# Expert tiles of a mixture-of-experts layer: loaded in four partition groups and turned by VectorE in 32 by 32 blocks

## The chip, the cores and the metric

The kernel runs on one core of a Trainium2 chip, as one launch. The metric is the time of an execution on the device in microseconds (us), as the median of several runs. The kernel is written out by hand: every instruction stands in the list of its engine, in the order of the source, and engines wait for each other through semaphores.

## What is computed

A graph layer (two attention convolutions over 206,250 edges, normalisation, residual) is followed by a feed-forward layer with eight experts, of which every node takes two. Only the second one is touched here. Cut to that part, the reference reads:

```python
N, D, H, E, TOP_K = 6250, 256, 1024, 8, 2
h = layernorm(x)
logits = h @ Wg + bg
top_w, top_i = top_k(logits, TOP_K)
w = dense(softmax(top_w), top_i)                     # [N, E], two non-zero entries in a row
out = 0
for e in range(E):
    out = out + w[:, e:e+1] * (gelu(h @ W1[e] + b1[e]) @ W2[e] + b2[e])
x = x + out
```

Everything is float32.

## The kernel before

The first three quarters of the program (to about 2360 us) make the graph layer, choose the experts and write every node's normalised row twice into the DRAM table `placed`, sorted by expert. A row of `placed` has 260 numbers (`ROWP`): 256 features, the node's number, its two weights and its first expert. The rest of the program is the expert stage, and the change lies there, with one edit in the loads ahead of it.

**The expert stage.** `placed` is cut into `SLOTS` = 105 tiles of 128 rows; each tile belongs to one expert, whose number is read from `reg` while the program runs. All eight experts' weights lie in SBUF: `w1s` and `w2s`. For tile t:

- SyncE (SP) loads the tile's 128 rows into `xs[:, s, :]`, s = t mod 2, one row in a partition, 1040 bytes each (L788, L795). There are two buffers. `tile_after` waits until TensorE has turned tile t (`tile_turned`) and until VectorE has taken node number and weights of tile t (`row_ids_copied`), and then loads tile t+2.
- TensorE turns the tile (`turn`, L1383): two transposes of 128 by 128 into the PSUM bank `ps4`. VectorE copies the result to `xsT[:, s]` (`turned`, L2159).
- VectorE copies the first-layer weights of the tile's expert, in two halves of 512 hidden units, to `w1_cur` (`take_weights`, L2166), and the bias (`take_bias`, L2170). `w1_cur` is a single buffer, so each half waits until the tile before has used it (`hidden_half_ready`).
- TensorE multiplies (`up`, L1392): 16 products of 128 by 128 by 128, which the trace shows as 32 instructions. ScalarE applies bias and gelu (L1243). TensorE multiplies with the second layer (`down`, L1398), 16 instructions in the trace, into `ps5`.
- VectorE takes the node numbers and weights of the next tile (`weights_of`, L2174 to L2180), adds `b2`, multiplies with the row's weight (L2207, L2209), and GpSimd adds the rows to the output in DRAM (L956).

**The order.** Each engine has a loop of its own over the tiles. TensorE's `one_tile(t)` is `up(t+1)`, `turn(t+2)`, `down(t)`. VectorE's `one_answer(t)` is:

```python
for h in range(2):
    hold(dve, 4, hidden_half_ready, ...)      # up(t+1) has used this half
    take_weights(h, e)                        # the weights of tile t+2
turned(s, t + 3)                              # L2159: ps4 -> xsT, tile t+2
hold(dve, 4, gelu_ready, t + 1)
take_bias(s, e)
hold(dve, 4, tile_loaded[1 - s], ...)
weights_of(1 - s, ...)                        # tile t+1; its last step but one raises row_ids_copied
...                                           # answer of tile t, once down(t) has ended
```

`hold` is a wait; inside a loop it also counts a spare semaphore up. The first load, turn and `up` stand ahead of the loops.

**The weights' loads.** `up_in(e)` (L720) brings expert e's first-layer weights in one DMA of 1 MB, `down_in(e)` (L723) the second-layer weights. SP issues them between the graph layer's own loads and stores, from about 2150 to 2340 us; VectorE and TensorE wait for all of them (`expert_weights_loaded`) when the expert stage begins.

Of the kernel before, what the change touches and what calls it, by code (L numbers as in the profile page):

```python
# [24 lines left out]
ALU = mybir.AluOpType  # L25
# [3 lines left out]
P = 128  # L29
N = 6250  # L30
D = 256
# [24 lines left out]
NEX = 8  # L56
HID = 1024
KD = D // P
# [15 lines left out]
ROWP = D + 4  # L74
# [25 lines left out]
LEVEL_ORDER = (0, LEV - 1, *range(1, LEV - 1))  # L100
STRETCHES = ((0, 5), (5, 9), (9, 13), (13, 17))
FIX_B = 7

assert SLOTS % 2 == 1 and FIX_B + 1 < PE0 - 1
assert NBLK * BLK == E and NG * GRP == NT and (NB + NA) % NS == 1 and sum(CO) == J1 and max(CO) * 2 * ROWS <= J * ROWS
# [7 lines left out]
def build(nc, x, src, dst, W0, as0, ad0, b0, W1, as1, ad1, b1, gamma, beta, Wg, bg, eW1, eb1, eW2, eb2, out):  # L113
    ctx = ExitStack()
    with ctx:
# [3 lines left out]
        def sem(name):  # L119
            return ctx.enter_context(nc.semaphore(name))  # L120
# [14 lines left out]
        placed = dram("placed", [NEX * REG + P + 2 * P, ROWP])  # L135
# [13 lines left out]
        AR = sb("AR", [P, AW])  # L149
# [16 lines left out]
        at = FB + PARTS * part_size - NT * D  # L166
# [3 lines left out]
        ident = sb("ident", [P, P])  # L170
# [166 lines left out]
        row_ids_copied = sem("row_ids_copied")  # L337
# [2 lines left out]
        tokens_placed = [sem(f"tokens_placed{i}") for i in range(4)]  # L340
        expert_weights_loaded = sem("expert_weights_loaded")
        tile_loaded = [sem("tile_loaded_a"), sem("tile_loaded_b")]
        tile_turned = sem("tile_turned")
        tile_turned_copied = sem("tile_turned_copied")
        hidden_half_ready = sem("hidden_half_ready")
        w1_half_ready = sem("w1_half_ready")
# [5 lines left out]
        def hold(eng, which, s, value):  # L352

            eng.wait_ge(s, value)
            if not isinstance(value, int):
                eng.sem_inc(held[which], 1)
# [72 lines left out]
        def exists(t):  # L429

            return not isinstance(t, int) or t < SLOTS

        V = nc.vector
# [108 lines left out]
        at = J * ROWS + 5 * GD  # L542
# [13 lines left out]
        w1s = AR[:, 0:NEX * KD * HID].rearrange("p (e k h) -> p e k h", e=NEX, k=KD)  # L556
        w2s = AR[:, NEX * KD * HID:2 * NEX * KD * HID].rearrange("p (e m d) -> p e m d", e=NEX, m=MH)
        at = 2 * NEX * KD * HID
        xs = AR[:, at:at + 2 * ROWP].rearrange("p (s d) -> p s d", s=2)
        at += 2 * ROWP  # L560
        xsT = AR[:, at:at + 2 * D].rearrange("p (s k t) -> p s k t", s=2, k=KD)
        at += 2 * D
        w1_cur = AR[:, at:at + KD * HID].rearrange("p (k h) -> p k h", k=KD)
# [17 lines left out]
        def _(sp):  # L581
            with nc.allow_non_contiguous_dma(reason="small tables, once"):
# [134 lines left out]
                    biased(g)  # L717

                def up_in(e):
                    sp.dma_start(w1s[:, e, :, :], eW1[e].rearrange("(k p) h -> p k h", p=P)).then_inc(expert_weights_loaded, 16)  # L720

                def down_in(e):
                    sp.dma_start(w2s[:, e, :, :], eW2[e].rearrange("(m p) d -> p m d", p=P)).then_inc(expert_weights_loaded, 16)  # L723
# [39 lines left out]
                for e in (0, 1):  # L763
                    up_in(e)
# [11 lines left out]
                for e in range(NEX):  # L776
                    r = sp.value_load(pad_at[0:1, e:e + 1], min_val=0, max_val=NEX * REG)
# [6 lines left out]
                def place_row(t):  # L784
                    return sp.value_load(reg[0:1, 1, at_tile(t)], min_val=0, max_val=NEX * REG)

                for s in range(2):
                    sp.dma_start(xs[:, s, :], placed[bass.ds(place_row(s), P), :]).then_inc(tile_loaded[s], 16)  # L788

                def tile_after(i, s):  # L790

                    r = place_row(i * 2 + (s + 2))
                    hold(sp, 0, tile_turned, i * 2 + (s + 1))
                    hold(sp, 0, row_ids_copied, i * 2 + (s + 1))
                    sp.dma_start(xs[:, s, :], placed[bass.ds(r, P), :]).then_inc(tile_loaded[s], 16)  # L795

                with sp.Fori(0, SLOTS // 2 - 1) as i:
                    for s in range(2):
# [7 lines left out]
        def _(pool):  # L806
# [168 lines left out]
        def _(act):  # L975
# [185 lines left out]
            def whole_batch(b, w=L, next_w=L):  # L1161
# [93 lines left out]
        def _(pe):  # L1255
            T = nc.tensor
# [3 lines left out]
            for q in range(2):  # L1260
                mm = T.matmul(ps[6 + q][:, 0:HB], ones[0:1, :], blk[:, q * HB:(q + 1) * HB], start=True, stop=True)
# [18 lines left out]
            for t in range(NT):  # L1280
# [3 lines left out]
                for k in range(KD):  # L1284
                    mm = T.transpose(ps[t % 2][:, k * P:(k + 1) * P], hrow[:, t % 2, k * P:(k + 1) * P], ident[:, :])
# [92 lines left out]
            pe.wait_ge(totals_masked, 1)  # L1378
            T.matmul(ps[6][:, GRP * NEX:GRP * NEX + NEX], ones[:, :], mask_sum[:, NG, :], start=True, stop=True).then_inc(totals_ready, 1)

            def turn(s):
                for k in range(KD):
                    mm = T.transpose(ps[4][:, k * P:(k + 1) * P], xs[:, s, k * P:(k + 1) * P], ident[:, :])  # L1383
                mm.then_inc(tile_turned, 1)

            def up(s, t):

                for h in range(2):
# [11 lines left out]
                mm.then_inc(answer_product_ready, 1)  # L1400

            pe.wait_ge(pads_then_tiles_ready, 2)
            pe.wait_ge(tile_loaded[0], 16)
            turn(0)
            pe.wait_ge(tile_turned_copied, 1)
            pe.wait_ge(tile_loaded[1], 16)
            turn(1)
            up(0, 0)
            pe.wait_ge(expert_weights_loaded, 32 * NEX)

            def one_tile(i, s):
                t = i * 2 + s
                e = pe.value_load(reg[0:1, 0, at_tile(t)], min_val=0, max_val=NEX - 1)
                if exists(t + 1):

                    pe.wait_ge(tile_turned_copied, i * 2 + (s + 2))
                    up(1 - s, i * 2 + (s + 1))
                if exists(t + 2):
                    pe.wait_ge(tile_loaded[s], i * 16 + 32)
                    turn(s)  # L1420
                pe.wait_ge(gelu_ready, i * 2 + (s + 1))
                if not (isinstance(t, int) and t == 0):

                    pe.wait_ge(answer_ready, t)
                down(s, e)
# [11 lines left out]
        def _(dve):  # L1437
# [715 lines left out]
            dd()  # L2153


            def turned(s, value):

                dve.wait_ge(tile_turned, value)
                V.tensor_copy(xsT[:, s, :, :], ps[4][:, 0:D].rearrange("p (k t) -> p k t", k=KD)).then_inc(tile_turned_copied, 1)  # L2159

            def expert_of(t):
                return dve.value_load(reg[0:1, 0, at_tile(t)], min_val=0, max_val=NEX - 1)
# [9 lines left out]
            def weights_of(s, e):  # L2172

                V.tensor_copy(expert_now[:, s, :], e8[:, bass.ds(e, 1)])  # L2174
                V.tensor_copy(next_id[:, s, :], xs[:, s, D:D + 1])
                dd()
                V.scalar_tensor_tensor(both_w[:, s, 0:1], xs[:, s, D + 3:D + 4], expert_now[:, s, :], xs[:, s, D + 1:D + 2], ALU.is_equal, ALU.mult)
                V.scalar_tensor_tensor(both_w[:, s, 1:2], xs[:, s, D + 3:D + 4], expert_now[:, s, :], xs[:, s, D + 2:D + 3], ALU.not_equal, ALU.mult).then_inc(row_ids_copied, 1)
                dd()
                V.tensor_tensor(wb[:, s, :], both_w[:, s, 0:1], both_w[:, s, 1:2], ALU.add)  # L2180

# [4 lines left out]
            def one_answer(i, s):  # L2186
                first = isinstance(i, int) and i == 0
                t = i * 2 + s
                if exists(t + 2):

                    e = expert_of(i * 2 + (s + 2))
                    for h in range(2):
                        hold(dve, 4, hidden_half_ready, i * 4 + (2 * s + h + 3))
                        take_weights(h, e)
                    turned(s, t + 3)
                    hold(dve, 4, gelu_ready, t + 1)
                    take_bias(s, e)
                if exists(t + 1):

                    hold(dve, 4, tile_loaded[1 - s], (i + (1 + s)) * 16)  # L2200
                    weights_of(1 - s, expert_of(i * 2 + (s + 1)))
                e = expert_of(t)
                dve.wait_ge(answer_product_ready, t + 1)
                if not first:

                    dve.wait_ge(answer_added, (t - 1) * 16)
                V.tensor_tensor(ys[:, s, :], ps[5][:, 0:D], eb2b[:, bass.ds(e, 1), :].rearrange("p a d -> p (a d)"), ALU.add)  # L2207
                dd()
                V.tensor_scalar(ys[:, s, :], ys[:, s, :], wb[:, s, 0:1], None, ALU.mult).then_inc(answer_ready, 1)  # L2209
                if exists(t + 1):  # L2210

                    if not (first and s == 0):
                        hold(dve, 4, answer_added, t * 16)
                    ids_of(1 - s)

            turned(0, 1)
            e = expert_of(0)
            dve.wait_ge(params_loaded, 16 * (7 + NEX))
            dve.wait_ge(expert_weights_loaded, 32 * NEX)
            for i in range(4):  # L2220
                dve.wait_ge(tokens_placed[i], 16 * 2 * GRP * (2 if i + 4 < NG else 1))
            for h in range(2):
                take_weights(h, e)
            take_bias(0, e)
            turned(1, 2)
            e = expert_of(1)
            for h in range(2):
                dve.wait_ge(hidden_half_ready, h + 1)
                take_weights(h, e)
            take_bias(1, e)  # L2230
            dve.wait_ge(tile_loaded[0], 16)
            weights_of(0, expert_of(0))
            dd()
            ids_of(0)
# [28 lines left out]
```

## Time and profile before

| | |
|---|---|
| median of 3 runs | 3139.34 us (3138.93 to 3140.51) |
| the profiled execution | 3140.3 us, its span 3138.6 us |
| busy in the span | TensorE 59%, VectorE 65%, ScalarE 50%, GpSimd 62% |
| DMA | 396 MB, 126 GB/s on average |
| granted TensorE clock, mean | 0.78 |

The span is what the profiler sees between the first and the last instruction; the 1.7 us around it belong to start and end. The page's slices (40 equal parts of 78 us) show two different programs: up to about 2360 us all engines are busy six to eight tenths and none is full; in the last ten slices TensorE stands at nine tenths or more, VectorE at four, ScalarE at three, GpSimd and the DMA engines at two. Busy shares of the whole span therefore say little here; the stage from 2360 us on has to be read by itself, tile by tile.

### The profile page before, as it was taken

The numbers are of one execution on the slowest core, as the hardware profiler recorded it, in microseconds if no ns is written. First come the engines' busy times: TensorE is split into PE (matmuls) and PEld (weight loads), VectorE is DVE, ScalarE is ACT, GpSimd is POOL, SyncE is SP. The second block draws the span as 40 slices with busy tenths as digits, with TensorE's granted clock in tenths as the row PEclk, the third lists the DMA queues.
The fourth block names the chain that finished last, engine by engine and source line by source line (L and its number), as shares of the span: only waits on it lengthen the run. The fifth ranks groups of instructions, "written<-read, shape, count | busy, mean of one in ns | idle before, by whom it ended". The sixth has DMA issues, their size and how long they took to land.

```text
span 3138.6 us, 38589 instructions
## 1 busy us (share of the span) xinstructions
PE 1857.4 (59%) x10116; PEld 1731.3 (55%) x10117; DVE 2038.7 (65%) x4266; ACT 1581.8 (50%) x2552; POOL 1938.1 (62%) x1920
## 2 busy tenths in 40 slices
PE   3700000056665665666666656603448999999998
PEld 1500000056665665656666656503348999999997
DVE  5668767766777667776776677778864444444443
ACT  4523332367777767677767667724333333333332
POOL 4777777777777777777777777777771222222222
PEclk9855555577888787888887888855559999999999
DMA  9445549644444443444444444366772222222222
GB/s 339 129 132 150 169 159 192 145 123 123 142 139 124 124 156 124 124 124 137 144 124 124 153 129 123 121 214 203 242 257 39 37 37 37 35 37 35 37 37 30
DMA packets 212912, 396.19 MB, mean 126 GB/s; under 512 B 76396, under 2 KB 164785, under 8 KB 206305
## 3 DMA queue, kind: packets, MB, share of 16 engines
q1 hardware_dynamic: 136049, 245.72, 23.3%
q0 software_dynamic: 75664, 149.21, 21.0%
q10 hardware_dynamic: 1120, 0.52, 0.1%
q14 instruction: 68, 0.56, 0.1%
q8 instruction: 11, 0.18, 0.0%
HBM read 203.53 MB, written 191.78 MB: 126 GB/s over the span
## 4 chain that ended last, share of the span: by engine, by line
POOL 45%; PE 25%; issue 16%; DVE 6%; DMA 3%; DVEq 2%; SPq 2%; ACT 1%; POOLq 0%; ACTq 0%
POOL AR L882 43%; PE ps L1392 12%; PE ps L1398 12%; DMA tables<-AR 1%; POOL adstart L842 1%; PE ps L1383 1%; DVE group_stats L1947 1%; ACT AR L1203 1%; SPq L603 1%; DMA state<-AR 1%; DVE AR L1710 1%; DVE AR L1663 1%; POOL placed L947 1%; DVEq L1705 1%; SPq L587 1%
## 5 line engine op out<-in xcount | busy, mean ns | idle before, releaser
L882 POOL DMA_INDIRECT AR<-tables,idx x1443 | 1378.3, 955 | 441.7 <-issue 439.1
L1299 PE MATMUL ps<-table_parts,onehot 128*128 128x408 f32 (+1 forms) x4080 | 904.7, 388 | 578.2 <-ACT onehot L1159 578.2
L1299 PEld LDWEIGHTS ps<-table_parts,onehot 128*128 128x128 f32 x4080 | 858.9, 222 | 624.1 <-ACT onehot L1159 528.0
L1084 ACT COPY AR<-AR 128x1984 f32<-128x1984 f32 (+3 forms) x110 | 395.7, 3597 | 350.4 <-DVE AR L1710 307.6
L956 POOL DMA_INDIRECT out<-AR,idb x105 | 183.1, 1743 | 594.2 <-issue 560.6
L1710 DVE TENSOR_TENSOR_SCAN AR<-ps,AR 128x512 f32<-128x512 f32 x404 | 454.2, 1197 | 0.0
L1392 PEld LDWEIGHTS ps<-AR 128*128 128x128 f32 x3360 | 393.4, 193 | 6.6 <-DVE AR L2166 1.3
L1392 PE MATMUL ps<-AR 128*128 128x128 f32 x3360 | 394.0, 276 | 0.9 <-DVE AR L2166 0.9
L1703 DVE TENSOR_TENSOR AR<-AR,ps 128x3968 f32<-128x3968 f32 (+1 forms) x51 | 353.2, 6925 | 0.0
L1682 DVE TENSOR_TENSOR AR<-AR,ps 128x248 f32<-128x248 f32 (+1 forms) x51 | 29.2, 572 | 433.5 <-DMA AR<-tables,idx 433.4
L2166 DVE COPY AR<-AR 128x1024 f32 x210 | 151.5, 722 | 208.2 <-PE ps L1392 206.7
L1159 ACT ACTIVATE onehot<-onehot 128x1536 fp32r<-128x1536 f32 (+1 forms) x160 | 250.4, 1565 | 5.1
L1243 ACT ACTIVATE AR<-ps,bcur 128x128 f32<-128x128 f32 x424 | 121.1, 369 | 258.6 <-PE ps L1392 258.5
L1243 ACT ACTIVATE room<-ps,bcur 128x128 f32<-128x128 f32 x416 | 118.9, 369 | 253.8 <-PE ps L1392 253.8
L1101 ACT ACTIVATE ps<-AR 128x248 f32<-128x248 f32 (+1 forms) x51 | 19.3, 379 | 352.3 <-DVE AR L1690 352.0
L1398 PE MATMUL ps<-AR 128*128 x848 | 191.9, 379 | 1.3 <-DVE AR L2209 1.3
L1398 PE MATMUL ps<-AR,room 128*128 x832 | 188.2, 379 | 0.0
L1155 ACT ACTIVATE onehot<-AR,minus_code 128x384 fp32r<-128x384 f16 x340 | 180.2, 604 | 5.0 <-DVE table_parts L1792 5.0
L1155 ACT ACTIVATE onehot<-room,minus_code 128x384 fp32r<-128x384 f16 x340 | 180.2, 604 | 0.0
L1326 PE MATMUL ps<-ident,sml 128*128 128x128 f32 x6 | 2.4, 501 | 283.5 <-DVE sml L1847 283.5
L1398 PEld LDWEIGHTS ps<-AR 128*128 128x128 f32 x848 | 157.0, 190 | 20.8 <-issue 1.7
L1398 PEld LDWEIGHTS ps<-AR,room 128*128 128x128 f32 x832 | 154.0, 190 | 18.8
(345 smaller groups left out, 2350.7 us busy)
## 6 DMA issues: line engine op xcount, KB each, us to landing
state<-AR SPq DMA_DIRECT2D x50, 2232.0 KB, 9.5
AR<-tables,idx POOLq DMA_INDIRECT x1492
AR<-in_L_ffn_W SPq DMA_DIRECT2D x16, 1024.0 KB, 9.7
AR<-placed SPq DMA_DIRECT2D x105, 130.0 KB, 2.1
adstart<-room SPq DMA_DIRECT2D x26, 496.0 KB, 12.4
AR<-adstart SPq DMA_DIRECT2D x50, 248.0 KB, 3.9
tables<-AR SPq DMA_DIRECT2D x49, 136.0 KB, 2.2
room<-tables SPq DMA_DIRECT2D x14, 476.0 KB, 4.2
```

The source lines that it names most:

```text
L882: pool.indirect_dma_start(out=G[s][:, j, 0:ROWT], out_offset=None, in_=table_rows, in_offset=bass.IndirectOffsetOnAxis(ap=idx[:, s, j:j + ...
L956: pool.indirect_dma_start(out=out, out_offset=bass.IndirectOffsetOnAxis(ap=idb[:, s, :], axis=0), in_=ys[:, s, :], in_offset=None, bounds_ ...
L1084: return S.copy(to.rearrange("p j (h c) -> p j h c", h=HD)[:, :, :, a:z], of[:, :, 1:n + 1].rearrange("p (c h) j -> p j h c", h=HD)[:, :, ...
L1155: last = S.activation(onehot[:, a, :], column_codes[b % 2], ACT.Abs, bias=minus_code[:, v:v + 1])
L1159: S.activation(onehot[:, first:end, :], onehot[:, first:end, :], ACT.Relu, bias=1.0, scale=-1.0).then_inc(marked_by_act, 1)
L1243: last = S.activation(hsT[s][:, m, :], ps[2 * s + h][:, (m % 4) * P:(m % 4 + 1) * P], ACT.Gelu, bias=bcur[:, s, m:m + 1])
L1299: return T.matmul(bank[:, 0:z], mark, table_parts[:, k, v * w:v * w + z], start=(a == 0 and k == 0), stop=(a == LEV - 1 and k == PARTS - 1))
L1392: mm = T.matmul(ps[2 * s + h][:, m * P:(m + 1) * P], w1_cur[:, k, (h * 4 + m) * P:(h * 4 + m + 1) * P], xsT[:, s, k, :], start=(k == 0), s ...
L1398: mm = T.matmul(ps[5][:, 0:D], hsT[s][:, m, :], AR[:, bass.ds(e * (MH * D) + (NEX * KD * HID + m * D), D)], start=(m == 0), stop=(m == MH ...
L1703: V.tensor_tensor(TS[:, 0:F, js].rearrange("p (c h) j -> p c h j", h=HD), rows_in[:, :, 0:F].rearrange("p j (h c) -> p c h j", h=HD), bc(W ...
L1710: V.tensor_tensor_scan(T2[:, i * step:(i + 1) * step], decays(w), T2[:, i * step:(i + 1) * step], 0.0, ALU.mult, ALU.add).then_inc(entry_u ...
L2166: V.tensor_copy(w1_cur[:, :, h * 512:(h + 1) * 512], w1s[:, bass.ds(e, 1), :, h * 512:(h + 1) * 512].rearrange("p a k h -> p (a k) h")).th ...
```

## The change

The tile is no longer turned by TensorE. VectorE's transpose instruction turns each 32 by 32 block in place (block by block, within a group of 32 partitions), so the tile has to arrive in such a shape that this is enough:

- **The load.** Partition group q (32 partitions) gets features 64q to 64q+63. Partition p of the group holds, for b = 0 to 3, the 64 features of row 32b+p. That is four DMAs of 32 partitions with four pieces of 256 bytes in each partition, and a fifth, of 128 partitions with 16 bytes each, for the ends of the rows (node number, weights, expert), which get a small buffer of their own, `row_ends`. Each raises `tile_loaded[s]` by 16, so a loaded tile counts 80.
- **The turn.** One VectorE instruction transposes the eight blocks of each group into `xsT[:, s]`. Feature 64q + 32k + j then lies in partition 32q + j, for k = 0, 1.
- **The weights.** The rows of `W1[e]` have to lie in the same order, so `up_in(e)` is four DMAs of 32 partitions (still two pieces of 4096 bytes in a partition).
- **The order.** In `one_answer(t)`, `turned` for tile t+2 now stands ahead of the two weight copies and waits for the load itself. SP's `tile_after` waits for VectorE's turn (`tile_turned_copied`) in place of TensorE's. `turn` and `tile_turned` are gone.

```diff
+QUAD = 32
+QUADS = P // QUAD
+TILE_LOADS = 16 * (QUADS + 1)
+WEIGHT_LOADS = 16 * (QUADS + 1)
...
                 def up_in(e):
-                    sp.dma_start(w1s[:, e, :, :], eW1[e].rearrange("(k p) h -> p k h", p=P)).then_inc(expert_weights_loaded, 16)
+                    for q in range(QUADS):
+                        sp.dma_start(w1s[q * QUAD:(q + 1) * QUAD, e, :, :],
+                                     eW1[e][q * KD * QUAD:(q + 1) * KD * QUAD, :].rearrange("(k p) h -> p k h", p=QUAD)).then_inc(expert_weights_loaded, 16)
...
+                def load_tile(s, first):
+
+                    for q in range(QUADS):
+                        sp.dma_start(xs[q * QUAD:(q + 1) * QUAD, s, :].rearrange("p (b f) -> p b f", b=QUADS),
+                                     placed[bass.ds(first, P), q * KD * QUAD:(q + 1) * KD * QUAD].rearrange("(b p) f -> p b f", p=QUAD)).then_inc(tile_loaded[s], 16)
+                    sp.dma_start(row_ends[:, s, :], placed[bass.ds(first, P), D:ROWP]).then_inc(tile_loaded[s], 16)
...
                     r = place_row(i * 2 + (s + 2))
-                    hold(sp, 0, tile_turned, i * 2 + (s + 1))
+                    hold(sp, 0, tile_turned_copied, i * 2 + (s + 1))
                     hold(sp, 0, row_ids_copied, i * 2 + (s + 1))
-                    sp.dma_start(xs[:, s, :], placed[bass.ds(r, P), :]).then_inc(tile_loaded[s], 16)
+                    load_tile(s, r)
...
-            def turn(s):
-                for k in range(KD):
-                    mm = T.transpose(ps[4][:, k * P:(k + 1) * P], xs[:, s, k * P:(k + 1) * P], ident[:, :])
-                mm.then_inc(tile_turned, 1)
...
-                if exists(t + 2):
-                    pe.wait_ge(tile_loaded[s], i * 16 + 32)
-                    turn(s)
                 pe.wait_ge(gelu_ready, i * 2 + (s + 1))
...
-            def turned(s, value):
+            def turned(s, pairs):
 
-                dve.wait_ge(tile_turned, value)
-                V.tensor_copy(xsT[:, s, :, :], ps[4][:, 0:D].rearrange("p (k t) -> p k t", k=KD)).then_inc(tile_turned_copied, 1)
+                dve.wait_ge(tile_loaded[s], pairs * TILE_LOADS)
+                V.transpose(xsT[:, s, :, :].rearrange("p k (b t) -> p b k t", t=QUAD), xs[:, s, :].rearrange("p (b k t) -> p b k t", b=QUADS, k=KD)).then_inc(tile_turned_copied, 1)
...
                     e = expert_of(i * 2 + (s + 2))
+                    turned(s, i + 2)
                     for h in range(2):
                         hold(dve, 4, hidden_half_ready, i * 4 + (2 * s + h + 3))
                         take_weights(h, e)
-                    turned(s, t + 3)
                     hold(dve, 4, gelu_ready, t + 1)
                     take_bias(s, e)
```

How the instructions stand on three engines, before and with the change (lines of the changed kernel are two to fourteen higher).

TensorE, in its loop: the second half of `up(t+1)`, then the turn of tile t+2 (`ps<-ident,AR`), then the start of `down(t)`. Before:

```order
L1392 MATMUL ps<-AR 128x128 [waits w1_half_ready]
L1392 MATMUL ps<-AR 128x128 x7
L1419 ISA
L1383 MATMUL ps<-ident,AR 128x128 [waits tile_loaded_a]
L1383 MATMUL ps<-ident,AR 128x128
L1398 ISA [waits answer_ready,gelu_ready]
L1398 MATMUL ps<-AR 128x256
```

With the change:

```order
L1401 MATMUL ps<-AR 128x128 [waits w1_half_ready]
L1401 MATMUL ps<-AR 128x128 x7
L1407 ISA [waits answer_ready,gelu_ready]
L1407 MATMUL ps<-AR 128x256
```

The two transposes and TensorE's wait for the load are gone from between the products.

VectorE, in its loop, from the start of `one_answer` to the bias (the copies of 128x2x512 are the halves of the weights). Before:

```order
L354 REGISTER_ALU
L2166 ISA [waits hidden_half_ready]
L2166 COPY AR<-AR 128x2x512
L354 REGISTER_ALU
L2166 ISA [waits hidden_half_ready]
L2166 COPY AR<-AR 128x2x512
L2158 REGISTER_ALU
L2159 COPY AR<-ps 128x256 [waits tile_turned]
L2170 ISA [waits gelu_ready]
L2170 COPY bcur<-eb1T 128x8
```

With the change:

```order
L2161 STREAM_TRANSPOSE AR<-AR 128x4x2x32 [waits tile_loaded_b]
L357 REGISTER_ALU
L2168 ISA [waits hidden_half_ready]
L2168 COPY AR<-AR 128x2x512
L357 REGISTER_ALU
L2168 ISA [waits hidden_half_ready]
L2168 COPY AR<-AR 128x2x512
L2172 ISA [waits gelu_ready]
L2172 COPY bcur<-eb1T 128x8
```

The turn moved from behind the weight copies to ahead of them, and it waits for the DMA queue where it waited for TensorE.

SP, in its loop: the load of one tile. Before:

```order
L785 TENSOR_LOAD reg
L785 ISA x2
L354 REGISTER_ALU
L795 ISA [waits tile_turned,row_ids_copied]
L795 DMA AR<-placed 128x260
```

With the change:

```order
L792 TENSOR_LOAD reg
L792 ISA x2
L357 REGISTER_ALU
L797 ISA [waits tile_turned_copied,row_ids_copied]
L797 DMA AR<-placed 32x4x64
L797 ISA
L797 DMA AR<-placed 32x4x64
L797 ISA
L797 DMA AR<-placed 32x4x64
L797 ISA
L797 DMA AR<-placed 32x4x64
L799 ISA
L799 DMA AR<-placed 128x4
```

One issue became five, all behind the same wait, and the waiting for TensorE became a waiting for VectorE.

## Rows read from the trace of the kernel before

**Rows 1.** Stretches: length, busy PE, PEld, DVE, ACT, POOL, PE clock, DMA share, GB/s.

```profile
2371.00:2386.00 15.00, 14.54 (x101) 13.53 (x100) 7.27 (x28) 4.61 (x17) 1.60 (x1) 1.00 0.19 36
...
2470.00:2600.00 130.00, 130.00 (x900) 122.62 (x899) 61.29 (x215) 41.15 (x144) 31.41 (x18) 1.00 0.23 36
```

**Rows 2.** Timeline, TensorE, one tile: start us, us, engine, line, operation, names, count.

```profile
2398.97 3.73 PE L1392 MATMUL ps<-AR 128*128 128x128 f32 x32
...
2402.54 0.38 PE L1383 MATMUL ps<-ident,AR 128*128 128x128 f32 x2
...
2402.76 3.62 PE L1398 MATMUL ps<-AR 128*128 x16
...
2406.22 3.73 PE L1392 MATMUL ps<-AR 128*128 128x128 f32 x32
```

**Rows 3.** Timeline, VectorE and SP, one tile; in brackets idle time before, and releaser.

```profile
2395.71 0.82 DVE L2166 COPY AR<-AR 128x1024 f32 x1 [1.09 <-PE ps L1392]
...
2396.45 0.41 DVE L2159 COPY AR<-ps 128x256 f32<-128x256 f32 x1
...
2397.43 0.21 DVE L2178 SCALAR_TENSOR_TENSOR both_w<-AR,expert_now 128x1 f32<-128x1 f32 x1
...
2397.88 51.18 SPq L795 DMA_DIRECT2D AR<-placed  x8
```

**Rows 4.** Timeline, VectorE, the tile after it.

```profile
2402.95 0.69 DVE L2166 COPY AR<-AR 128x1024 f32 x1 [0.72 <-PE ps L1392]
2403.56 0.42 DVE L2159 COPY AR<-ps 128x256 f32<-128x256 f32 x1
2403.89 0.16 DVE L2170 COPY bcur<-eb1T 128x8 f32 x1
...
2404.81 0.21 DVE L2178 SCALAR_TENSOR_TENSOR both_w<-AR,expert_now 128x1 f32<-128x1 f32 x1
```

**Rows 5.** Line L795, SP's load of a tile: count, duration ns min/median/max, starts; landing.

```profile
L795 SPq FUSED_REGOPS  x103: 42/42/42, 2371.2 to 3107.7; - x103
L795 SPq MOVE AR<-placed x103: 29/29/29, 2371.3 to 3107.8; - x103
L795 SPq DMA_DIRECT2D AR<-placed x103: 337/338/346, 2371.4 to 3107.9; - x103
...
DMA to landing us min/median/max: 1.9/2.1/2.2
```

**Rows 6.** Timeline, SP, two DMAs of 128 pieces issued back to back.

```profile
1026.30 0.43 SPq L643 DMA_DIRECT2D idx<-srcp  x1
1026.77 0.43 SPq L638 DMA_DIRECT2D AR<-adstart  x1
```

**Rows 7.** Line L643, 48 loads of 124 bytes into each of 128 partitions: landing.

```profile
DMA to landing us min/median/max: 1.7/4.0/4.3
```

**Rows 8.** VectorE groups of 2470 to 3000 us: count, busy us, mean ns, idle before, releaser.

```profile
L2207 DVE TENSOR_TENSOR AR<-ps,room 128x256 f32<-128x256 f32 x73 | 31.0, 425 | 101.2 <-PE ps L1398 101.2
```

**Rows 9.** Line L676, eight small loads from one queue: as rows 5.

```profile
L676 SPq DMA_DIRECT2D eb1T<-in_L_ffn_b x8: 582/870/2972, 281.1 to 289.8; - x8
...
DMA to landing us min/median/max: 2.8/3.3/6.2
```

**Rows 10.** Timeline, SP, around the last weight loads.

```profile
2299.43 0.91 SPq L720 DMA_DIRECT2D AR<-in_L_ffn_W  x2
...
2311.32 0.38 SPq L753 DMA_DIRECT2D out<-AR  x1
...
2336.05 0.99 SPq L723 DMA_DIRECT2D AR<-in_L_ffn_W  x2
```

**Rows 11.** Timeline, TensorE, the first tiles of the expert stage.

```profile
2360.95 0.66 PE L1383 MATMUL ps<-ident,AR 128*128 128x128 f32 x2 [25.01 <-DMA AR<-placed]
...
2373.50 0.44 PE L1383 MATMUL ps<-ident,AR 128*128 128x128 f32 x2 [0.46 <-DMA AR<-placed]
```

More of the change, by code:

```diff
@@ L342, in build @@
         tile_loaded = [sem("tile_loaded_a"), sem("tile_loaded_b")]
-        tile_turned = sem("tile_turned")
         tile_turned_copied = sem("tile_turned_copied")
@@ L558, in build @@
         at = 2 * NEX * KD * HID
-        xs = AR[:, at:at + 2 * ROWP].rearrange("p (s d) -> p s d", s=2)
-        at += 2 * ROWP
+        xs = AR[:, at:at + 2 * D].rearrange("p (s d) -> p s d", s=2)
+        at += 2 * D
+        row_ends = AR[:, at:at + 2 * (ROWP - D)].rearrange("p (s d) -> p s d", s=2)
+        at += 2 * (ROWP - D)
         xsT = AR[:, at:at + 2 * D].rearrange("p (s k t) -> p s k t", s=2, k=KD)
@@ L785, in place_row @@
                     return sp.value_load(reg[0:1, 1, at_tile(t)], min_val=0, max_val=NEX * REG)
+                def load_tile(s, first):
[3 more added lines that the diff above has]
+                    sp.dma_start(row_ends[:, s, :], placed[bass.ds(first, P), D:ROWP]).then_inc(tile_loaded[s], 16)
                 for s in range(2):
-                    sp.dma_start(xs[:, s, :], placed[bass.ds(place_row(s), P), :]).then_inc(tile_loaded[s], 16)
+                    load_tile(s, place_row(s))
                 def tile_after(i, s):
                     r = place_row(i * 2 + (s + 2))
-                    hold(sp, 0, tile_turned, i * 2 + (s + 1))
+                    hold(sp, 0, tile_turned_copied, i * 2 + (s + 1))
                     hold(sp, 0, row_ids_copied, i * 2 + (s + 1))
-                    sp.dma_start(xs[:, s, :], placed[bass.ds(r, P), :]).then_inc(tile_loaded[s], 16)
+                    load_tile(s, r)
                 with sp.Fori(0, SLOTS // 2 - 1) as i:
@@ L1402, in _ @@
             pe.wait_ge(pads_then_tiles_ready, 2)
-            pe.wait_ge(tile_loaded[0], 16)
-            turn(0)
             pe.wait_ge(tile_turned_copied, 1)
-            pe.wait_ge(tile_loaded[1], 16)
-            turn(1)
             up(0, 0)
-            pe.wait_ge(expert_weights_loaded, 32 * NEX)
+            pe.wait_ge(expert_weights_loaded, WEIGHT_LOADS * NEX)
             def one_tile(i, s):
@@ L2174, in weights_of @@
                 V.tensor_copy(expert_now[:, s, :], e8[:, bass.ds(e, 1)])
-                V.tensor_copy(next_id[:, s, :], xs[:, s, D:D + 1])
+                V.tensor_copy(next_id[:, s, :], row_ends[:, s, 0:1])
                 dd()
-                V.scalar_tensor_tensor(both_w[:, s, 0:1], xs[:, s, D + 3:D + 4], expert_now[:, s, :], xs[:, s, D + 1:D + 2], ALU.is_equal, ALU.mult)
-                V.scalar_tensor_tensor(both_w[:, s, 1:2], xs[:, s, D + 3:D + 4], expert_now[:, s, :], xs[:, s, D + 2:D + 3], ALU.not_equal, ALU.mult).then_inc(row_ids_copied, 1)
+                V.scalar_tensor_tensor(both_w[:, s, 0:1], row_ends[:, s, 3:4], expert_now[:, s, :], row_ends[:, s, 1:2], ALU.is_equal, ALU.mult)
+                V.scalar_tensor_tensor(both_w[:, s, 1:2], row_ends[:, s, 3:4], expert_now[:, s, :], row_ends[:, s, 2:3], ALU.not_equal, ALU.mult).then_inc(row_ids_copied, 1)
                 dd()
@@ L2198, in one_answer @@
                 if exists(t + 1):
-                    hold(dve, 4, tile_loaded[1 - s], (i + (1 + s)) * 16)
+                    hold(dve, 4, tile_loaded[1 - s], (i + (1 + s)) * TILE_LOADS)
                     weights_of(1 - s, expert_of(i * 2 + (s + 1)))
@@ L2218, in _ @@
             dve.wait_ge(params_loaded, 16 * (7 + NEX))
-            dve.wait_ge(expert_weights_loaded, 32 * NEX)
+            dve.wait_ge(expert_weights_loaded, WEIGHT_LOADS * NEX)
             for i in range(4):
@@ L2224, in _ @@
             take_bias(0, e)
-            turned(1, 2)
+            turned(1, 1)
             e = expert_of(1)
@@ L2230, in _ @@
             take_bias(1, e)
-            dve.wait_ge(tile_loaded[0], 16)
             weights_of(0, expert_of(0))
```

## The prediction

> **What bounds the kernel now.** I read the slices first: TensorE is full only in the last quarter, so the change can gain only there. The stretches confirm it: from 2470 to 2600 us TensorE is busy for 130.00 of 130.00 us at a granted clock of 1.00, that is 2.4 GHz, VectorE for 61, and DMA stands at 0.23 [rows 1]. One tile is then TensorE's own work. The timeline gives it start to start: the first-layer products begin at 2398.97, the turn at 2402.54, the second layer at 2402.76, the next tile at 2406.22 [rows 2]. A tile takes 7.25 us, and 0.22 of it is the turn. Nobody else sets the pace: VectorE waits in every tile for TensorE to release a half of the weights, 1.09 and 0.72 us [rows 3, 4]. SP's load of 130 KB lands 2.1 us after its issue [rows 5], early enough today.
>
> **What it removes.** The turn goes from 102 tiles of the steady stage (the 103 loads of [rows 5] less the first, counted with the start below). That is 102 x 0.22 = 22.4 us, all on the path, since TensorE has no idle time there. A tile would take 7.25 - 0.22 = 7.03 us. VectorE's copy out of PSUM (0.33 us to the next start) goes too, and a transpose comes: its load hardly changes.
>
> **What it adds: a loop that does not pass through TensorE.** This is the heart of the case. The load of tile t+2 starts when VectorE has taken the row ids of tile t. With the change VectorE waits for that load at the head of its round, turns the tile, makes two weight copies and the bias, and only then takes the row ids of the tile after, which release the next load. So loads never overlap each other, and one round cannot be shorter than one load plus that piece of VectorE's list. Before, the turn came late in the list and this loop had room. Its parts:
>
> - Row ids taken (2397.43 + 0.21 = 2397.64) to the load's issue at 2397.88 [rows 3]: 0.24 us.
> - Five issues instead of one, so four spacings. An issue takes 0.34 us and has two small instructions of 0.04 and 0.03 before it [rows 5]; between instructions SP leaves 0.04 (1026.30 + 0.43 to 1026.77) [rows 6]. 0.34 + 0.07 + 3 x 0.04 = 0.53; four are 2.12 us. Against that: an issue right behind another takes 0.43 and not 0.34 [rows 6]; then a spacing is 0.62 and four are 2.48. I take 2.12, because there 0.04 us lay between the issues, and here 0.19 of other instructions do.
> - The fifth transfer, 16 bytes in a partition, from issue to landing. No such load is in the trace. 124 bytes in a partition land in 1.7 us at best (the 4.0 of the median belongs to a stage with more traffic) [rows 7], 1040 bytes in 2.1 [rows 5]. I take 1.7: the size is nearest, and the queues are quiet here.
> - From landing to VectorE's start: 0.1, an estimate; of SP's 0.24 above some 0.15 are its own instructions and gaps, the rest is the signal.
> - The transpose of 128 by 256. The trace has none. A tensor operation of that shape that handles one element a cycle takes 0.43 us [rows 8]; the lower bound is VectorE's smallest instruction, 0.16, the upper one the copy of 1024 elements, 0.69 [rows 4]. I take 0.43, the row of the same shape.
> - First to second weight copy: a copy holds the engine for 2396.45 - 2395.71 = 0.74 [rows 3] or 2403.56 - 2402.95 = 0.61 us [rows 4]; mean 0.67.
> - Second copy's start to row ids taken: 2397.64 - 2395.71 = 1.93 [rows 3] and 2405.02 - 2402.95 = 2.07 [rows 4]. Both hold the PSUM copy, 2403.89 - 2403.56 = 0.33, which goes: 1.60 and 1.74, mean 1.67. If VectorE's sequencer and not the engine was the limit there, all 2.07 stay.
>
> Sum: 0.24 + 2.12 + 1.7 + 0.1 + 0.43 + 0.67 + 1.67 = 6.93 us. TensorE needs 7.03. **So TensorE still sets the pace, by a tenth of a microsecond a tile.** With every part at its low end the loop is 6.52 and nothing changes; with every part at its high end it is 0.24 + 2.48 + 2.1 + 0.1 + 0.69 + 0.74 + 2.07 = 8.42, and the kernel loses 102 x 1.17 = 119 us. That is the whole uncertainty of this case.
>
> **Two edits with a cover.** SP is busy for five issues and the number of the next tile, some 3.5 us of 7.03; nothing else is in its list. The weights' loads become 32 issues instead of 8. The 24 extra ones cost SP 0.91 / 2 = 0.46 each, 11 us in all, with the same bytes. Six stand between 2300 and 2311 us, where SP waits 11 us, six more between 2311 and 2336 [rows 10]; the others lie ahead of waits of the same kind. I cost them at nothing; the cover is the graph layer's own work, and without it they would delay SP's next store by up to 11 us. The weights are used at 2362 us at the earliest, 25 us after the last issue.
>
> **The start.** The first load lands 2.12 - 0.4 = 1.7 us later, while the first turn by TensorE, 0.66 [rows 11], is replaced by a transpose inside VectorE: the first product comes about 1.1 us later. At the third tile TensorE no longer waits 0.46 for its load and turns (0.28 start to start) [rows 11], but its products wait for the longer load. I count +0.9 us.
>
> Sum: -22.4 + 0.9 = -21.5 us. The profiled execution took 3140.3 (span 3138.6 and 1.7 around it), which lies 1.0 above the median of 3139.34; on its scale the result is 3118.8, on that of the median 3117.8. I forecast 3118 us.
>
> **A rule that speaks against it.** Small loads issued one behind the other do overlap in this trace: eight of them start from 281.1 to 289.8 us, 1.24 us apart, and each lands 2.8 us or more after its issue [rows 9]. The Trainium skill, "DMA: Bandwidth & Descriptors", section "Rules for kernel authors", says of two transfers to disjoint partition halves that they serialize and that one transfer of 128 partitions is to be used. Whether that means their bytes (they use the same engines) or their whole time, it says nothing of; the second reading is the last rival below.
>
> **The rivals.**
>
> 1. *The gain is only partly had.* The loop lies between 7.03 and 7.19 us, for example because the fifth transfer lands in 1.9 us: the loop is 7.13, a tile gains 0.12, in all 102 x 0.12 - 0.9 = 11 us, 3128 us. For it: the margin is 0.1 us and five parts are uncertain by as much. Against: the low end of most parts is also open, and below 7.03 they cost nothing.
> 2. *Nothing that can be measured.* About 0.2% (6.3 us) is what a measurement of this kernel can tell from no change. That is a loop of 7.19 to 7.31: with the fifth transfer at 2.1 us it is 7.33, just about there. TensorE would have lost its transposes and have waited instead. Some 3140 us.
> 3. *Slower: VectorE's wait for the load becomes the bound.* It decides from a loop of 7.31 us on. If the issues follow each other at 0.62 and the last lands in 2.1, the loop is 0.24 + 2.48 + 2.1 + 0.1 + 0.43 + 0.67 + 1.67 = 7.69, and the time 3139 + 102 x 0.44 + 0.9 = 3185 us. For it: both values are rows of this trace. Against: neither is the row that is nearest. TensorE's clock should not add to it: with 0.46 us of waiting in 15 us it kept 1.00 [rows 1, 11].
> 4. *The five transfers run one after the other.* Each 1.7 us: 8.5 us of load, a loop of 11.6 us, 102 x 4.36 = 445 us lost, about 3585 us. Against: the overlap of small loads that the trace shows.
>
> That the change doesn't take the transposes off TensorE can be excluded by the order of its instructions.
>
> **How the numbers follow.** The forecast (loop hidden, 3115 to 3121) has 0.52; rival 1 (3121 to 3133) 0.20; rival 2 (3133 to 3145.6) 0.12; rival 3 0.14; rival 4 0.02. Faster by over 0.2% is the first two, 0.72; within 0.2% 0.12; slower 0.16. The range takes the first three cases, 3115 to 3146; it leaves out rivals 3 and 4.
>
> **What the changed profile would show.** Right: no TensorE rows on the turn, TensorE busy all the time between 2470 and 3000 us, a tile in 7.03 us, VectorE still waiting for TensorE before its second weight copy, and the transposes' idle time before them, if any, without effect. The terms are to be read one by one: the spacing of SP's issues (0.53), the landing of the fifth (1.7), the transpose (0.43). Wrong: gaps on TensorE before the first-layer products, ended by VectorE, and the chain of waits running through SP, DMA and VectorE instead of TensorE; then the loop's parts above say which was too short. A stage before 2360 us that got longer would show the weights' loads uncovered.

## The result, and the profile after

The changed kernel takes 3119.52 us (median of 6 runs, 3118.0 to 3122.0), the kernel before 3139.51 beside it: a ratio of 0.9937, interval 0.9924 to 0.995. That is 20.0 us less, where 21.5 were forecast: 3118 us was the forecast, 3119.5 is the result. The profiled execution took 3119.13 us, its span 3117.4 (3138.6 before), so between the two profiled executions lie 21.2 us.

The gain is in the expert stage. The stretch of [rows 1], and TensorE's timeline of a tile in that stage:

```profile
2470.00:2600.00 130.00, 130.00 (x897) 122.63 (x896) 62.90 (x221) 42.25 (x149) 31.98 (x19) 1.00 0.29 37
```

```profile
2701.54 3.73 PE L1401 MATMUL ps<-AR 128*128 128x128 f32 x32
2705.11 3.62 PE L1407 MATMUL ps<-AR,room 128*128 x16
2708.56 3.73 PE L1401 MATMUL ps<-AR 128*128 128x128 f32 x32
```

TensorE is still busy for all of the 130 us, at the same granted clock of 1.00. A tile is 2708.56 - 2701.54 = 7.02 us, where [rows 2] have 7.25: first layer and second layer follow each other with nothing between. VectorE is as busy as before (62.90 us against 61.29), and DMA stands at 0.29 instead of 0.23, with about the same GB/s. What grew is the number of pieces: 65391 packets from 2470 to 3000 us, where there were 21062.

One round of the load, in the timeline of VectorE and SP. L2180 raises `row_ids_copied`, L797 are the four loads of partition groups, L799 the row ends, L2161 the transpose:

```profile
2482.25 0.21 DVE L2180 SCALAR_TENSOR_TENSOR both_w<-AR,expert_now 128x1 f32<-128x1 f32 x1
...
2482.69 1.83 SPq L797 DMA_DIRECT2D AR<-placed  x4
...
2484.70 0.35 SPq L799 DMA_DIRECT2D AR<-placed  x1
...
2486.39 0.45 DVE L2161 STREAM_TRANSPOSE AR<-AR 128x256 f32<-128x256 f32 x1 [1.43 <-DMA AR<-placed]
```

Row ids at 2482.46, first issue 0.23 us later; the fifth issue 2.01 after the first, so a spacing is 0.50; and 1.69 from the fifth issue to the start of the transpose. VectorE waits for the load here, as the bracket says. The list of who waited for whom (2470 to 3000 us; columns: total us, times, longest us) shows it for every tile. Below it stands the group of weight copies in the kernel before, over the same stretch (columns: busy us, mean ns, idle us before them, and what ended it):

```profile
DVE AR L2161 <- DMA AR<-placed: 116.0, 76, 1.9
...
DVE AR L2168 <- PE ps L1401: 6.8, 28, 0.4
```

```profile
L2166 DVE COPY AR<-AR 128x1024 f32 x146 | 105.5, 722 | 144.7 <-PE ps L1392 144.7
```

It waits for the load 76 times, 1.5 us on average. The wait for TensorE before the weight copies has shrunk from 144.7 us to 6.8. VectorE's wait for TensorE was replaced by one for the load, and TensorE, which is never idle in this stretch, loses nothing by it.

The start, TensorE's timeline, first the kernel before (the products that follow the turns of [rows 11]), then after:

```profile
2363.70 9.35 PE L1392 MATMUL ps<-AR 128*128 128x128 f32 x64 [0.89 <-DVE AR L2166]
...
2377.24 0.94 PE L1392 MATMUL ps<-AR 128*128 128x128 f32 x7
```

```profile
2364.81 9.44 PE L1401 MATMUL ps<-AR 128*128 128x128 f32 x64 [29.11 <-DVE AR L2168]
...
2378.24 3.81 PE L1401 MATMUL ps<-AR 128*128 128x128 f32 x32 [0.53 <-DVE AR L2168]
```

The first product comes 1.1 us later and the third tile's products 1.0 us later. The times may be set side by side because the first load is issued at 2358.80 us before and at 2358.84 after. From there on the changed kernel gains 0.22 us a tile.

### The profile page after: what moved, and what is told of

It is laid out like the page before. It is cut to its first block, busy times and chain, and to the rows that moved or that the text cites. A ratio compares the mean times of both kernels' runs of the same rounds, so it can differ in the third digit from the quotient of the medians.

```text
span 3117.4 us, 39302 instructions
## 1 busy us (share of the span) xinstructions
PE 1836.7 (59%) x9906; PEld 1710.5 (55%) x9907; DVE 2034.6 (65%) x4266; ACT 1581.8 (51%) x2552; POOL 1930.3 (62%) x1920
## 4 chain that ended last, share of the span: by engine, by line
POOL 44%; PE 25%; issue 15%; DVE 7%; DMA 3%; DVEq 2%; ACT 2%; SPq 0%; POOLq 0%; ACTq 0%
POOL AR L896 43%; PE ps L1401 12%; PE ps L1407 12%; DMA tables<-AR 1%; PE ps L1284 1%; DVE AR L1712 1%; DVEq L1707 1%; DVE group_stats L1949 1%; ACT AR L1217 1%; DMA state<-AR 1%; DMA AR<-in_dst,node_index 1%; DVE AR L1665 1%; POOL placed L961 1%; POOL adstart L856 1%; DMA AR<-tables,idx 0%
## 5 line engine op out<-in xcount | busy, mean ns | idle before, releaser
L970 POOL DMA_INDIRECT out<-AR,idb x105 | 176.2, 1678 | 580.2 <-issue 544.7
L2161 DVE STREAM_TRANSPOSE AR<-AR 128x256 f32<-128x256 f32 x105 | 46.8, 446 | 178.6 <-DMA AR<-placed 178.6
```

Of the source, the lines that this page charges most:

```text
L970: pool.indirect_dma_start(out=out, out_offset=bass.IndirectOffsetOnAxis(ap=idb[:, s, :], axis=0), in_=ys[:, s, :], in_offset=None, bounds_ ...
L2161: V.transpose(xsT[:, s, :, :].rearrange("p k (b t) -> p b k t", t=QUAD), xs[:, s, :].rearrange("p (b k t) -> p b k t", b=QUADS, k=KD)).the ...
```

## The experiments

The open question after the result is how much room is left. The prediction's sum put the loop (load, turn, weight copies, row ids, next load) at 6.93 us, a tenth under TensorE's tile. The first tiles of the profile after speak for more room. There VectorE catches up after the late start, the loop runs at its own speed, and SP's issues show it (timeline, SP):

```profile
2379.55 1.82 SPq L797 DMA_DIRECT2D AR<-placed  x4
...
2385.79 1.82 SPq L797 DMA_DIRECT2D AR<-placed  x4
...
2392.45 1.82 SPq L797 DMA_DIRECT2D AR<-placed  x4
...
2398.69 1.82 SPq L797 DMA_DIRECT2D AR<-placed  x4
```

Three rounds of 6.24, 6.66 and 6.24 us take 19.14, or 6.38 each. So there were two theories of the margin, 0.65 us or 0.1, and a third, that no such loop exists. They are told apart by making the loop longer in steps. In the recorded expectations, theory A counts with 6.34 us, from the starts of the turns, and 0.50 for an issue. Each group of runs has its own runs of the kernel before, on its own chip: 3137.24 us beside the first four, 3142.91 beside the last four.

**Is it TensorE's list at all?** Two transposes per tile put back, that nobody waits for:

```diff
+            def idle_turn():
+                for k in range(KD):
+                    T.transpose(ps[4][:, k * P:(k + 1) * P], ident[:, :], ident[:, :])
...
                     up(1 - s, i * 2 + (s + 1))
+                if exists(t + 2):
+                    idle_turn()
                 pe.wait_ge(gelu_ready, i * 2 + (s + 1))
```

> The changed kernel, with two transposes per tile put back on TensorE where the turn stood; they turn the identity into an unused PSUM bank, wait for nothing and nobody reads them. Theory: the whole gain is the 0.22 us per tile that TensorE's list got shorter, so 102 x 0.22 = 22 us come back, 3142 us, as slow as the kernel before. Rival: the gain came from something else that went with the turn (the copy out of PSUM on VectorE, TensorE's wait for the load); then the time stays within 5 us of 3119.5.

Measured: 3140.32 us, ratio to the kernel before 1.0008 (0.9998 to 1.0018). Timeline, TensorE:

```profile
2702.42 3.73 PE L1405 MATMUL ps<-AR 128*128 128x128 f32 x32
2705.99 0.38 PE L1397 MATMUL ps<-ident 128*128 128x128 f32 x2
2706.21 3.62 PE L1411 MATMUL ps<-AR 128*128 x16
2709.67 3.73 PE L1405 MATMUL ps<-AR 128*128 128x128 f32 x32
```

A tile is 7.25 us again, to the hundredth, and the whole gain is gone: 21.8 us more than the next kernel on the same chip, which is as fast as the change. So the gain is TensorE's 0.22 us a tile. The copy out of PSUM and TensorE's wait for the load, which stay away here, were worth nothing that can be measured.

**How much room has the loop?** One, two and three more loads of the row ends, into a place that nobody reads; SP issues them behind the five, and VectorE waits for all:

```diff
-TILE_LOADS = 16 * (QUADS + 1)
+MORE = 1
+TILE_LOADS = 16 * (QUADS + 1 + MORE)
...
                     sp.dma_start(row_ends[:, s, :], placed[bass.ds(first, P), D:ROWP]).then_inc(tile_loaded[s], 16)
+                    for m in range(MORE):
+                        sp.dma_start(unread[:, s, m, :], placed[bass.ds(first, P), D:ROWP]).then_inc(tile_loaded[s], 16)
```

> The changed kernel with a sixth load per tile: the row ends once more, into a place that nobody reads; VectorE waits for all six. It lengthens the loop load - turn - weight copies - row ids by one spacing of SP's issues, 2.01 / 4 = 0.50 us in the profile after, and touches nothing else. Theory A: the loop by itself is much shorter than the forecast's sum, about 6.34 us, as the first tiles of the profile after show, where VectorE catches up (turns at 2377.07 and, four tiles on, at 2402.41); 6.84 is under TensorE's 7.03 and the time stays at 3119.5 within 3 us. Theory B: the forecast's sum is right, 6.93 us; the loop is 7.43, 102 x 0.40 = 41 us lost, 3160. Theory C: there is no such loop (loads of the two buffers overlap): 3119.5.

Measured: 3118.52 us, ratio 0.9942 (0.9925 to 0.9958), as fast as the change itself. TensorE is busy all the time:

```profile
2470.00:2600.00 130.00, 130.00 (x895) 122.49 (x895) 60.82 (x222) 42.79 (x150) 30.46 (x19) 1.00 0.28 38
```

> As the kernel with one more load, but two more: the loop grows by 1.00 us. Theory A (loop of 6.34): 7.34 us, 102 x 0.31 = 32 us lost, 3151, with gaps on TensorE before the first-layer products that end with VectorE. Theory B (6.93): 7.93 us, 92 us lost, 3211. Theory C (no loop): 3119.5.

Measured: 3151.91 us, ratio 1.0045 (1.0028 to 1.0061). Now the loop is the longer one. In TensorE's timeline 3.69 us lie between the start of the second layer and that of the next tile, where the changed kernel has 3.45. The gap doesn't show in the modelled ends of the products, but in the bracket of the weight loads (PEld), which wait for VectorE's copy. VectorE's timeline of the same stretch shows its part of the loop when TensorE doesn't hold it up:

```profile
2600.40 3.84 PE L1406 MATMUL ps<-AR 128*128 128x128 f32 x32
2604.12 3.71 PE L1412 MATMUL ps<-AR,room 128*128 x16
2607.81 3.65 PEld L1406 LDWEIGHTS ps<-AR 128*128 128x128 f32 x32 [0.37 <-DVE AR L2173]
2607.81 3.84 PE L1406 MATMUL ps<-AR 128*128 128x128 f32 x32
```

```profile
2606.74 0.45 DVE L2166 STREAM_TRANSPOSE AR<-AR 128x256 f32<-128x256 f32 x1 [2.82 <-DMA AR<-placed]
2607.10 1.25 DVE L2173 COPY AR<-AR 128x1024 f32 x2
2608.27 0.16 DVE L2177 COPY bcur<-eb1T 128x8 f32 x1
...
2608.88 0.21 DVE L2185 SCALAR_TENSOR_TENSOR both_w<-AR,expert_now 128x1 f32<-128x1 f32 x1
...
2613.85 0.45 DVE L2166 STREAM_TRANSPOSE AR<-AR 128x256 f32<-128x256 f32 x1 [2.90 <-DMA AR<-placed]
...
2616.26 0.21 DVE L2185 SCALAR_TENSOR_TENSOR both_w<-AR,expert_now 128x1 f32<-128x1 f32 x1
```

From the start of the transpose to the row ids: 2609.09 - 2606.74 = 2.35 us in one tile, 2616.47 - 2613.85 = 2.62 in the next. The two values alternate through the stage: in every other tile VectorE sits idle for 0.27 us before it starts on the row ids. The second extra load cost 3151.91 - 3118.52 = 33.4 us, 0.33 us for each of 102 tiles. In the trace the tiles of the steady stretch are 7.33 us apart on average, 0.30 more than TensorE's 7.03.

> As the kernel with one more load, but three more: the loop grows by 1.50 us. Theory A: 7.84 us, 102 x 0.81 = 83 us lost, 3202; between this kernel and the one with two more loads lie 0.50 x 102 = 51 us, one for one. Theory B: 8.43 us, 143 us lost, 3262. Theory C: 3119.5.

Measured: 3201.61 us, ratio 1.0203 (1.0186 to 1.022), 49.7 us over the kernel with two, which is 0.49 us a tile for one more issue. In the trace the tiles are 7.82 us apart. TensorE's timeline and the stretch:

```profile
2607.25 3.84 PE L1406 MATMUL ps<-AR 128*128 128x128 f32 x32 [0.41 <-DVE AR L2173]
...
2614.94 3.84 PE L1406 MATMUL ps<-AR 128*128 128x128 f32 x32 [0.40 <-DVE AR L2173]
```

```profile
2470.00:2600.00 130.00, 122.40 (x793) 108.80 (x792) 53.99 (x196) 37.63 (x132) 26.21 (x17) 1.00 0.28 35
```

All three came out as theory A said: 3119.5, 3151 and 3202 were expected, 3118.5, 3151.9 and 3201.6 measured. The loop exists (theory C fails), and by itself it takes about 6.4 us, not 6.93 (theory B fails). The traces say the same: from the first issue to the last take 2.01 us in the changed kernel, 2.95 with two more loads and 3.44 with three, and 7.33 - 0.94 and 7.82 - 1.43 both leave 6.39. An extra issue is then 0.47 or 0.48 us. Theory A's 6.34 was a little too low and its 0.50 a little too high, and in the sums the two nearly cancel. With gaps of this size in every tile the granted clock stays at 1.00.

**Does VectorE's part count in the same way?** The transpose three times, two of them for nobody, each followed by `dd()`, the drain instruction that this kernel puts between steps of VectorE that depend on each other:

```diff
...
+                for n in range(2):
+                    V.transpose(unread[:, s, :, :].rearrange("p k (b t) -> p b k t", t=QUAD), xs[:, s, :].rearrange("p (b k t) -> p b k t", b=QUADS, k=KD))
+                    dd()
                 V.transpose(xsT[:, s, :, :].rearrange("p k (b t) -> p b k t", t=QUAD), xs[:, s, :].rearrange("p (b k t) -> p b k t", b=QUADS, k=KD)).then_inc(tile_turned_copied, 1)
```

> The changed kernel with the transpose made three times, the first two into a place that nobody reads, with a drain behind each. It tests VectorE's part of the loop as the extra loads tested SP's: each extra turn adds 0.37 (start to next start in the profile after) to 0.50 us (with its drain). Theory: loop 6.45 + 2 x 0.50 = 7.45 us, 102 x 0.42 = 43 us lost, 3162; with 0.37 each 7.19, 16 us lost, 3136. Rival: only the loads count, VectorE's part is hidden beside them: 3119.5.

Measured: 3179.06 us, ratio 1.0114 (1.0097 to 1.0131), against 3120.2 for the kernel with the late turn, below, on the same chip. VectorE's timeline:

```profile
2600.61 0.96 DVE L2164 STREAM_TRANSPOSE AR<-AR 128x256 f32<-128x256 f32 x2 [1.98 <-DMA AR<-placed]
2601.65 0.45 DVE L2166 STREAM_TRANSPOSE AR<-AR 128x256 f32<-128x256 f32 x1
```

That VectorE's part lies in the loop is shown: 58.9 us are lost, and the rival expected nothing. The size was missed, by 17 us against the 3162 that were expected. A turn with its drain takes 1.04 / 2 = 0.52 us, and in the trace the tiles are 7.56 us apart, where 7.45 was expected; that makes 11 of the 17 us, and the rest isn't explained. Without the two extra turns, 1.04, the loop would be 6.52, a little over the 6.4 from above. Set beside the kernel with two more loads, the way from the last issue to the first turn is 0.07 us longer here (1.73 against 1.66), and VectorE's list behind the turns is longer by 0.13 in every other tile. Why they are is open.

**Do the partition groups cost anything outside the loop?** Two loads in place of five, with whole rows:

```diff
-TILE_LOADS = 16 * (QUADS + 1)
+TILE_LOADS = 16 * 2
...
-                    for q in range(QUADS):
-                        sp.dma_start(xs[q * QUAD:(q + 1) * QUAD, s, :].rearrange("p (b f) -> p b f", b=QUADS),
-                                     placed[bass.ds(first, P), q * KD * QUAD:(q + 1) * KD * QUAD].rearrange("(b p) f -> p b f", p=QUAD)).then_inc(tile_loaded[s], 16)
+                    sp.dma_start(xs[:, s, :], placed[bass.ds(first, P), 0:D]).then_inc(tile_loaded[s], 16)
```

> The changed kernel with two loads per tile instead of five: 128 partitions with all 256 features of a row, and the row ends. What is left out is the order that the turn needs: the products are those of wrongly placed features; number, size and order of all other instructions stay. Theory (TensorE sets the pace at 7.03 us, the loop of 6.45 us has room): the loop is shorter by three spacings, 1.5 us, VectorE's wait for the load goes, and the time stays at 3119.5 within 3 us, less the 1 us that the start lost. Rival: the partition groups cost something outside the loop (more packets beside the answers' DMAs); then it is faster by more than 5 us.

Measured: 3120.80 us, ratio 0.9929 (0.9912 to 0.9945). Against the kernel before that is 22 us, where the change itself gained 20.0 in its own comparison; the intervals overlap. The next kernel, which keeps all five loads, took 3120.20 us on this chip. So the five loads and their 640 pieces a tile, instead of two with 256, cost no time that can be measured. One thing was expected and didn't come: VectorE's wait for the load is smaller but not gone, 23.8 us in 40 tiles of 76 in the list of waits, where the change has 116.0. This kernel also gives the landing of a transfer of 16 bytes in a partition, of which the trace before had none (line L797 in this kernel, the row ends):

```profile
DMA to landing us min/median/max: 1.6/1.8/2.1
```

**Does it matter where the turn stands?** Behind the weight copies:

```diff
-                    turned(s, i + 2)
                     for h in range(2):
                         hold(dve, 4, hidden_half_ready, i * 4 + (2 * s + h + 3))
                         take_weights(h, e)
+                    turned(s, i + 2)
```

> The changed kernel with VectorE's turn behind the two weight copies, where it stood before. The weight copies then no longer wait for the load and lie beside it: the loop is shorter by about 1.25 us (0.57 between the copies and 0.6 behind them). Theory: no change, 3119.5 within 3 us, since TensorE sets the pace; the order that the change chose is neither what gains nor what costs. Rival: the place ahead of the copies holds up TensorE here and there; then this is faster by more than 5 us.

Measured: 3120.20 us, ratio 0.9927 (0.991 to 0.9943), the same within the intervals. VectorE waits for TensorE again, before both weight copies, as it did before the change:

```profile
DVE AR L2168 <- PE ps L1401: 150.4, 152, 1.3
```

No wait for the load is left in that list. The weight copies lie beside the load instead of behind it, and the loop is shorter: one free round at the start takes 5.55 us (SP's issues at 2377.07 and 2382.62), where the change took 6.24. That is 0.7 less and not the 1.25 that was expected. By that this is the order with more room, but how much more was not measured, since no run made its loop longer; and it doesn't show in the time as long as TensorE is the bound.

**Are the weights' loads covered?** The kernel before, with the weights in 32 issues:

```diff
-                    sp.dma_start(w1s[:, e, :, :], eW1[e].rearrange("(k p) h -> p k h", p=P)).then_inc(expert_weights_loaded, 16)
+                    for q in range(4):
+                        sp.dma_start(w1s[q * 32:(q + 1) * 32, e, :, :],
+                                     eW1[e][q * KD * 32:(q + 1) * KD * 32, :].rearrange("(k p) h -> p k h", p=32)).then_inc(expert_weights_loaded, 16)
...
```

> The kernel before, with one edit of the change alone: the first-layer weights in four DMAs of 32 partitions per expert, 32 issues instead of 8. What is left out is the matching order of the features, so the products are of wrongly placed rows of W1; everything else is as before. Theory: SP's waits cover the 24 issues, no change against the kernel before, within 3 us. Rival: SP's stores are late, up to 11 us slower.

Measured: 3143.58 us, ratio 1.0002 (0.9993 to 1.0012). No change: the interval ends at 3.8 us and leaves the rival's 11 out. In the profile after the change, SP's timeline shows both the price and the cover:

```profile
2299.17 4.09 SPq L726 DMA_DIRECT2D AR<-in_L_ffn_W  x8
...
2311.07 0.40 SPq L760 DMA_DIRECT2D out<-AR  x1
...
2312.67 7.08 SPq L726 DMA_DIRECT2D AR<-in_L_ffn_W  x8
...
2336.18 1.01 SPq L730 DMA_DIRECT2D AR<-in_L_ffn_W  x2
```

Eight issues take 4.09 and 7.08 us, 0.51 and 0.89 each. The store at 2311.07 and the last loads at 2336.18 start where they did in [rows 10], at 2311.32 and 2336.05.

## Why the prediction was right

**The gain.** 102 tiles at 0.22 us, all on TensorE's path. A tile went from 7.25 to 7.02 us, and two idle transposes put all of it back. Right, in mechanism and size: the result lies in the first case of the forecast, in which the loop stays hidden.

**The start.** The first product was to come 1.1 us later and the third tile 0.9; measured are 1.1 and 1.0. The first turn, which waits for the longer load, starts at 2362.66 us, 1.7 after the one in [rows 11], as was counted.

**The loop.** That it exists, that its parts add up one for one, and that it stays under TensorE's tile was right. Its length was not: 6.93 us was forecast, 6.38 is what the first tiles show, and the runs with more loads agree. That is even below the sum of all low ends, 6.52 in the prediction (its terms add up to 6.53), because two parts, the spacings and the way from the last issue to VectorE's start, came out 0.11 us shorter each than the lowest value they had been given. Part by part, the first three from the profile after and the fourth from the kernel with two more loads:

| part | forecast | measured |
|---|---|---|
| row ids to the first issue | 0.24 | 0.23 |
| four spacings of SP's issues | 2.12 | 2.01 |
| fifth issue to VectorE's start | 1.7 + 0.1 | 1.69 |
| transpose, weight copies, to row ids | 0.43 + 0.67 + 1.67 = 2.77 | 2.35 and 2.62 |
| sum | 6.93 | 6.3 to 6.6 |

Half of the excess is in the fourth line. The transpose lasts 0.45 us, as the tensor operation of the same shape had suggested, but the copy behind it starts after 0.36, and the two copies follow each other faster when nothing holds them: 2607.10 to 2608.27 is 1.17 for both, 0.58 each. The prediction had read their spacing from tiles in which TensorE set the pace, and took the mean of 0.74 and 0.61; the shorter would have been nearer. The longer one belongs to a copy of 0.82 us during which GpSimd was adding rows to the output (L956). From 2470 to 3000 us of the kernel before, the copies that ran clear of L956 took 0.70 us at most and the others up to 0.81, which points to GpSimd as the cause but doesn't show it. So the margin was 0.65 us and not 0.1. The error had no effect on the time, because it lay on the side on which the loop is hidden. That it lay there was luck as far as the sum goes, which left a tenth of a microsecond where five parts were uncertain by as much. In hindsight the chances given to rivals 1 to 3 were too high.

**The rivals.** Rivals 1 to 3 name the mechanism that the runs with more loads then showed; their loop is longer than the real one. Rival 3 needs 0.9 us more than it has. With two more loads the kernel is just that, slower than before by 0.45%, with VectorE's wait for the load as the bound. Rival 4 (five transfers one after the other) fails: from the first issue to the start of the transpose it takes 2.01 + 1.69 = 3.7 us, not 8.5. The Trainium skill's rule on partition halves ("DMA: Bandwidth & Descriptors", "Rules for kernel authors") says that such transfers serialize, since they share the same DMA engines, and advises one transfer of 128 partitions. Taken of whole transfers, from issue to landing, the trace doesn't agree: 3.7 us is less than half of 8.5. Whether the bytes of the four parts go one after the other no run shows. The advice itself fits: the kernel with whole rows loads a tile in two issues, 0.52 us apart, where the four parts and the row ends cost 2.01, and the parts bring no gain in return.

**The covered edits.** The weights' loads cost nothing that can be measured, as forecast; an issue took 0.51 to 0.89 us where 0.46 had been counted, which the cover bore.

**What the changed profile was to show.** All of it appeared, one part weaker than forecast: VectorE was to keep waiting for TensorE before its second weight copy, and the list has this wait only 28 times in 76 tiles, 6.8 us in all. A part of it is not in the list, because the first copy is still running meanwhile: second copies start 0.80 us after the first on average, and 0.57 in the kernel with two more loads, where TensorE doesn't hold them.

## What to carry to other kernels

Here, work taken off the engine that is never idle paid its full length, start to start, and work of the other engines, moved or added, gained and cost nothing while there was room; so the whole question of such a change is the room. Look for the new loops that an added wait closes (here load, turn, copies, row ids, load) and add up one round: it competes with the bound as a sum, not part by part. The room can be measured by making the loop longer in known steps until the time follows one for one.

## What the runs showed that had not been expected

- A DMA of 32 partitions with four pieces of 256 bytes each is issued in 0.32 us by SP's queue, no more than one of 128 partitions with 1040 bytes, 0.34 [rows 5]; the spacing of the five in a row was 0.50 us (2.01 / 4), and each further one of the row ends took 0.46 to 0.49.
- VectorE's transpose of 128 by 256 float32 values took 0.446 us in each of 105 tiles (0.445 to 0.448):

```profile
L2161 DVE STREAM_TRANSPOSE AR<-AR x105: 445/446/448, 2362.7 to 3090.7; 128x256 f32<-128x256 f32 x105
```

- The median of the kernel before was 3137.2, 3139.5 and 3142.9 us in the three comparisons, a spread of 0.18%, about as much as one of them can resolve. Only kernels beside the same runs of the kernel before should be set against each other to a few microseconds.
